# A post-norm layer with selected keys: attention scores by quads of heads from rounded halves, and a float32 projection

### What is the reference?

```python
# x: (2, 512, 256); 16 query heads and 4 key heads, each 16 wide; 64 keys are selected per sequence
imp = (gelu(x @ W1 + b1) @ W2 + b2)[..., 0]
_, idx = top_k(imp, 64); idx = sort(idx)
k, v = split(take_along_axis(x, idx) @ Wkv, 2)
q = rope(x @ Wq, arange(512)); k = rope(k, idx)
scores = einsum('bhld,bhkd->bhlk', q, repeat(k, 4)) * 16 ** -0.5
scores = where(idx > position, -1e9, scores)
attn = softmax(scores) * sigmoid(imp[idx])
x = layernorm(x + (attn @ repeat(v, 4)) @ Wo)
h = silu(x @ gate_w.T * gate_s) * (x @ up_w.T * up_s)      # 704 wide
x = layernorm(x + (h @ down_w.T) * down_s)
```

### Which lines change?

Queries are rounded to float32r by ScalarE (`query_high`) and their remainder is taken by GpSimd (`query_low`); both lie side by side for each quad of four heads, so that one 128x128 transpose puts the high part of a quad over its low part. That stack is the stationary of two float32r products of 256 columns: against the rounded keys on all 128 rows, and against the keys' remainder on 64 rows with zeros below. The bf16 mask product stays ahead of them. Key blocks are built by four VectorE passes and a subtraction, after a ScalarE copy that rounds the turned keys. The projection multiplies in float32 and its split into high and low parts is gone. Places of some buffers, the order of the early query work and the scratch of the weight sums (`low_sum`) are moved.

```diff
-        QR_BUFS = 4
+        QR_BUFS, ST_BUFS = 3, 3
-        qr = sb("qr", [P, QR_BUFS, D])
-        qT = sb("qT", [P, DC, NB * L])
+        qr = sb("qr", [P, 2, D])
+        qhl = sb("qhl", [P, QR_BUFS, QUADS, 2, QROWS], F32R)
+        stack_a = sb("stack_a", [P, ST_BUFS, QUADS, P], F32R)
-        QT_AT, NORM_LAG, OT_LAG, WO_LAG, LN_LAG = -3, 4, 5, 6, 6
+        QT_AT, HI_AT, NORM_LAG, OT_LAG, WO_LAG, LN_LAG = -2, -4, 4, 5, 6, 6
...
+            nc.gpsimd.memset(key_id.bitcast(F32), 0.0).then_inc(s_keyid, 1)
...
+            def query_low(g):
+
+                pool.wait_ge(s_qhi, g + 1)
+                pool.tensor_tensor(qhl[:, g % QR_BUFS, :, 1, :], qr[:, g % 2, :].rearrange("p (q d) -> p q d", d=QROWS),
+                                   qhl[:, g % QR_BUFS, :, 0, :].bitcast(F32), ALU.subtract).then_inc(s_qlo, 1)
...
-            for g in range(G):
-                rope(g)
-                if g == NT - 1:
-                    pool.wait_ge(s_wo_hi, 1)
-                    pool.tensor_tensor(wo_lo, wo[:, :, :], wo_hi.bitcast(F32), ALU.subtract).then_inc(s_wo_lo, 1)
-                    gu_low(0)
-                    gu_low(1)
...
+            rope(0)
+            query_low(0)
+            rope(1)
+            query_low(1)
+            rope(2)
+            query_low(2)
+            rope(3)
+            gu_low(0)
+            query_low(3)
+            gu_low(1)
+            rope(4)
+            for c in range(NT):
+                pick(c)
+            query_low(4)
+            rope(5)
+            gu_low(2)
+            query_low(5)
+            rope(6)
+            gu_low(3)
+            query_low(6)
+            norm1(0)
+            rope(7)
             for g in range(1, G):
+                if g == 2:
+                    query_low(G - 1)
...
             def take_qT(g):
                 act.wait_ge(s_qTp, g + 1)
-                act.activation(qT[:, :, tok(g)], oT_bank[:, 0:D].rearrange("p (c t) -> p c t", c=DC), ACT.Copy).then_inc(s_qT, 1)
+                if g >= ST_BUFS:
+                    act.wait_ge(s_scores, 2 * (g - ST_BUFS) + 2)
+                act.activation(stack_a[:, g % ST_BUFS, :, :], oT_bank[:, :].rearrange("p (q t) -> p q t", q=QUADS), ACT.Copy).then_inc(s_qT, 1)
+
+            def query_high(g):
+                act.wait_ge(s_qr, g + 1)
+                if g >= QR_BUFS:
+                    act.wait_ge(s_qTp, g - QR_BUFS + 1)
+                act.activation(qhl[:, g % QR_BUFS, :, 0, :], qr[:, g % 2, :].rearrange("p (q d) -> p q d", d=QROWS), ACT.Copy).then_inc(s_qhi, 1)
+
+            def keys_high(b):
+                act.wait_ge(s_kT, b + 1)
+                act.activation(khs[:, b, :], sel_bank[:, 0:QUADS * KS], ACT.Copy).then_inc(s_khs, 1)
...
             def key_blocks(b):
 
-                dve.wait_ge(s_kT, b + 1)
-                for c in range(DC):
-                    v.tensor_tensor(kblk[:, b, c, :, :],
-                                    sel_bank[:, c * KS:(c + 1) * KS].unsqueeze(1).to_broadcast([P, HH, KS]),
-                                    blk.unsqueeze(2).to_broadcast([P, HH, KS]), ALU.mult).then_inc(s_kblk, 1)
+                dve.wait_ge(s_khs, b + 1)
...
+                for half in range(DC):
+                    spread(kT, P, 2 * half, keys_a, s_ka)
+                    if half == 0:
+                        v.tensor_tensor(low, kT[0:QROWS, :], khs[0:QROWS, b, :].bitcast(F32), ALU.subtract).then_inc(s_klo, 1)
+                        dve.wait_ge(s_klo, b + 1)
+                    spread(low, QROWS, 2 * half, keys_b, s_kblk)
...
-                    v.tensor_tensor(oT_lo[:, g % 2, :, :], oT_bank[:, 0:D].rearrange("p (c t) -> p c t", c=DC),
-                                    oT[:, g % 2, :, :].bitcast(F32), ALU.subtract).then_inc(s_oTlo, 1)
...
             def qT_mm(g):
-                pe.wait_ge(s_qr, g + 1)
+                pe.wait_ge(s_qlo, g + 1)
...
-                two_transposes(oT_bank, qr[:, g % QR_BUFS, :], s_qTp)
+                for q in range(QUADS):
+                    last = nc.tensor.transpose(oT_bank[:, q * P:(q + 1) * P],
+                                               qhl[:, g % QR_BUFS, q, :, :].bitcast(F32).rearrange("p n d -> p (n d)"), ident)
+                last.then_inc(s_qTp, 1)
...
-                mm(score_bank(k)[:, :], qT[:, half, tok(g)], kblk[:, b, half, :, :], start=False, stop=True).then_inc(s_scores, 1)
+                outs = [score_bank(k)[:, q * QH * KS:(q + 1) * QH * KS] for q in range(2)]
+                pe.wait_ge(s_ka, DC * b + half + 1)
+                for q in range(2):
+                    mm(outs[q], stack_a[:, g % ST_BUFS, 2 * half + q, :], keys_a[:, b, 2 * half + q, :, :], start=False, stop=False)
+                    if q == 0:
+                        pe.wait_ge(s_kblk, DC * b + half + 1)
+                    last = mm(outs[q], stack_a[:, g % ST_BUFS, 2 * half + q, :], keys_b[:, b, 2 * half + q, :, :], start=False, stop=q == 1)
+                last.then_inc(s_scores, 1)
...
                 for c in range(DC):
-                    for wh in (wo_hi, wo_lo):
-                        mm(wo_bank[:, 0:D], oT[:, g % 2, c, :], wh[:, c, :], start=c == 0 and wh is wo_hi, stop=False)
-                pe.wait_ge(s_oTlo, g + 1)
-                for c in range(DC):
-                    last = mm(wo_bank[:, 0:D], oT_lo[:, g % 2, c, :], wo_hi[:, c, :], start=False, stop=c == DC - 1)
+                    last = mm(wo_bank[:, 0:D], oT[:, g % 2, c, :], wo[:, c, :], start=c == 0, stop=c == DC - 1)
                 last.then_inc(s_wo, 1)
...
             qkv_mm(NT + 1)
+            qT_mm(1)
+            qkv_mm(NT + 2)
...
             scores(0)
-            qT_mm(1)
+            qkv_mm(NT + 3)
             scores(1)
             imp_mm(1)
             for step in range(STEPS):
-                g = tile_at(step, QT_AT)
-                if g is not None and g > 1:
-                    qT_mm(g)
...
                 if step == KEYS_AT:
                     key_mm(1)
+                g = tile_at(step, QT_AT)
+                if g is not None and g > 1:
+                    qT_mm(g)
```

More of the change, by code:

```diff
@@ L25 @@
 COPIES = P // KS
+QUADS = KVH
+QH = H // KVH
+QROWS = QH * HD
 THETA = 10000.0
@@ L54 @@
 BLK_AT = HALFM_AT + 2
-ONE_AT = BLK_AT + HH
+ONE_AT = BLK_AT + QH
 CW = ONE_AT + 1
@@ L119, in layer_kernel @@
         ones = const[:, ONE_AT:ONE_AT + 1]
-        blk = const[:, BLK_AT:BLK_AT + HH]
+        blk = const[:, BLK_AT:BLK_AT + QH]
         identb = sb("identb", [P, KS], BF16)
@@ L133, in layer_kernel @@
         ks = sb("ks", [P, NB, KVH, HD])
-        krep = sb("krep", [P, NB, KVH, H // KVH, HD])
-        imp = krep[:, :, :, :, :].rearrange("p b k r d -> p (b k r d)")
-        kblk = sb("kblk", [P, NB, DC, HH, KS])
+        khs = hid_hi[:, NB + 1, :].rearrange("p (b n) -> p b n", b=NB)
+        key_mem = hid_lo[:, :, :].rearrange("p s t -> p (s t)")
+        KEYW = NB * QUADS * QH * KS
+        keys_a = key_mem[:, 0:KEYW].rearrange("p (b q h k) -> p b q h k", b=NB, q=QUADS, h=QH)
+        keys_b = key_mem[:, KEYW:2 * KEYW].rearrange("p (b q h k) -> p b q h k", b=NB, q=QUADS, h=QH)
         vblk = sb("vblk", [P, NB, KVH, 2, HD + 1])
         maskT = sb("maskT", [P, NB, L], BF16)
-        QR_BUFS = 4
+        QR_BUFS, ST_BUFS = 3, 3
         qraw = sb("qraw", [P, G, D])
@@ L151, in layer_kernel @@
         o = sb("o", [P, 2, D])
[L152 to L155, removed]
+        oT = sb("oT", [P, 2, DC, P])
         Y1_BUFS = 3
         y1 = sb("y1", [P, Y1_BUFS, D])
+        krep = y1[:, 0:2, :].rearrange("p n (k r d) -> p (n k) r d", k=KVH // 2, r=2 * QH)
+        imp = qraw[:, 0:2, :].rearrange("p n d -> p (n d)")
         st1 = sb("st1", [P, G, 6])
@@ L163, in layer_kernel @@
         idle = sb("idle", [P, 4])
-        warm = maskT[:, 0, :]
+        warm = ahead[:, 0, :]
         epsc = sb("epsc", [P, 1])
@@ L183, in layer_kernel @@
             sem(n) for n in ("l_early", "l_const", "l_qkv", "l_table", "l_x", "l_wo", "l_gu", "l_dw", "l_ds"))
-        names = """warm xhi xlo xhi1 xlo1 wqkv_hi wqkv_lo gu_hi gu_lo dw_hi dw_lo lo_sum flagp flag order row identb ones eps half hone h hT impb imp ownp impc iotap rank S2 eg eg1 gate
-            qkv qraw qc qs qr qTp qT selp sel kc ks krep kT kblk gatem vblk maskT
-            scores nmax sh pr prTp prT pv rden o oTp oT oTlo wo_hi wo_lo wo y1 st1 mv1 ve1 rs1 nm1 x1 x1Tp x1T x1lo
+        names = """warm xhi xlo xhi1 xlo1 wqkv_hi wqkv_lo gu_hi gu_lo dw_hi dw_lo lo_sum flagp flag order row identb keyid ones eps half hone h hT impb imp ownp impc iotap rank S2 eg eg1 gate
+            qkv qraw qc qs qr qhi qlo qTp qT selp sel kc ks krep kT khs ka klo kblk gatem vblk maskT
+            scores nmax sh pr prTp prT pv rden o oTp oT wo y1 st1 mv1 ve1 rs1 nm1 x1 x1Tp x1T x1lo
             gup sil hidf hhi hlo hlo_dve down z2 y2 y2_pool st2 mv2 sd2 rs2 nm2 x2 x2_last stored""".split()
         s = {n: sem("s_" + n) for n in names}
```

(117 more changed lines are left out.)

### What does the profiler show before the change?

The page is one execution under the profiler, slowest core; times in us unless marked ns, Lnnn a source line. Parts: engine busy times, 40 slices in busy tenths (PEclk is TensorE's granted clock), DMA queues, the critical chain, the costliest instruction groups (busy, mean ns, idle before and its releaser), DMA issues.

```text
span 112.0 us, 2018 instructions
## 1 busy us (share of the span) xinstructions
PE 103.4 (92%) x613; PEld 81.0 (72%) x613; DVE 80.6 (72%) x197; ACT 69.1 (62%) x146; POOL 69.2 (62%) x108
## 2 busy tenths in 40 slices
PE   5968999999999999999999999999979999999910
PEld 2213598666787787978787779998858797899910
DVE  4086665696898699988979796739634776479882
ACT  5005548269987653878687547675564645786870
POOL 7100889958999997999803123313888443699830
PEclk9999999999999999999999999999999999999997
DMA  2999985000000000000000000000000000000244
GB/s 73 225 342 396 411 302 222 0 0 0 6 3 0 0 6 6 0 0 0 0 0 0 6 0 0 0 6 3 0 0 0 0 6 0 0 3 6 96 138 141
DMA packets 3899, 6.71 MB, mean 60 GB/s; under 512 B 1328, under 2 KB 2736, under 8 KB 3632
## 3 DMA queue, kind: packets, MB, share of 16 engines
q1 hardware_dynamic: 3744, 6.43, 16.7%
q10 hardware_dynamic: 144, 0.14, 0.5%
HBM read 5.52 MB, written 1.05 MB: 59 GB/s over the span
## 4 chain that ended last, share of the span: by engine, by line
PE 76%; POOL 6%; DMA 5%; DVE 4%; issue 3%; ACT 3%; POOLq 0%; DVEq 0%; ACTq 0%
PE bank L961 12%; PE bank L984 11%; PE bank L1039 10%; PE bank L1028 9%; PE bank L898 7%; PE bank L968 6%; DMA xT_mem<-xT_dram 5%; PE bank L909 4%; PE bank L874 4%; PE bank L959 3%; PE bank L1005 3%; PE bank L938 2%; PE bank L884 2%; PE bank L1008 1%; POOL hid_hi L398 1%
## 5 line engine op out<-in xcount | busy, mean ns | idle before, releaser
L961 PE MATMUL bank<-kblk,qT 128*128 128x512 f32 x32 | 16.3, 592 | 0.0
L288 DVE SCALAR_TENSOR_TENSOR sh<-bank,early,pr 128x512 f32<-128x512 f32 (+1 forms) x12 | 9.0, 750 | 9.6 <-ACT pr L488 9.6
L984 PE MATMUL bank<-vblk,prT 128*128 128x34 f32 x128 | 15.7, 268 | 0.0
L984 PEld LDWEIGHTS bank<-vblk,prT 128*128 128x128 f32 x128 | 15.6, 192 | 0.2
L488 ACT ACTIVATE pr<-bank,early 128x512 f32<-128x512 f32 (+1 forms) x12 | 8.2, 685 | 9.7 <-PE bank L1039 9.7
L742 DVE TENSOR_REDUCE nmax<-bank 128x8 f32<-128x512 f32 x16 | 11.0, 685 | 3.1 <-PE bank L961 3.1
L553 ACT ACTIVATE prT<-bank 128x512 f32<-128x512 f32 x16 | 9.5, 594 | 5.6 <-PE bank L968 5.5
L968 PEld LDWEIGHTS bank<-const,pr 128*128 128x128 f32 x64 | 7.8, 141 | 6.9 <-issue 6.6
L398 POOL TENSOR_TENSOR hid_lo<-sh,hid_hi 128x512 fp32r<-128x512 f32 x7 | 9.0, 1297 | 6.1 <-ACT hid_hi L494 6.0
L567 ACT ACTIVATE pr<-sh 128x512 f32<-128x512 f32 x16 | 10.0, 627 | 4.5 <-DVE sh L746 4.5
L1028 PE MATMUL bank<-xT_hi,gu_hi 128*128 128x512 f32 x44 | 12.7, 406 | 0.0
(11 more groups left out here) (129 smaller groups left out, 258.8 us busy)
## 6 DMA issues: line engine op xcount, KB each, us to landing
ffn_mem<-gu_dram SPq DMA_DIRECT2D x1, 1408.0 KB, 8.5
xT_mem<-xT_dram SPq DMA_DIRECT2D x2, 512.0 KB, 5.9
xT_mem<-x_dram SPq DMA_DIRECT2D x1, 1024.0 KB, 4.7
out_dram<-ffn_mem SPq DMA_DIRECT2D x8, 128.0 KB, 1.7
ffn_mem<-dw_dram SPq DMA_DIRECT2D x1, 768.0 KB, 9.8
wqkv<-wqkv_dram SPq DMA_DIRECT2D x1, 384.0 KB, 5.8
wo<-wo_dram SPq DMA_DIRECT2D x1, 256.0 KB, 6.6
early<-early_dram ACTq DMA_DIRECT2D x1, 134.5 KB, 2.2
```

Source lines behind the costliest of these rows:

```text
L288: nc.vector.scalar_tensor_tensor(out=hidf[0:rows, n % 3, :], in0=up, scalar=us[0:rows, i:i + 1], in1=sil[0:rows, n % 2, :], op0=ALU.mult, ...
L961: mm(score_bank(k)[:, :], qT[:, half, tok(g)], kblk[:, b, half, :, :], start=False, stop=True).then_inc(s_scores, 1)
L984: last = mm(pv_bank[:, at:at + 2 * (HD + 1)], prT[:, k % 3, j, :], vblk[:, g // NT, kv, :, :], start=True, stop=True)
```

### How fast was the old version?

| what | value |
|---|---|
| median of 3 runs (lowest to highest) | 113.51 us (113.42 to 113.72) |
| the profiled execution: its own time; its span | 113.72 us; 112.0 us |
| TensorE matmul busy | 103.4 us (92%) |
| VectorE busy | 80.6 us (72%) |
| ScalarE busy | 69.1 us (62%) |
| GpSimd busy | 69.2 us (62%) |
| GpSimd, busy tenths in 40 slices | 7100889958999997999803123313888443699830 |
| chain that ended last, shares | PE 76%, POOL 6%, DMA 5%, DVE 4%, issue 3%, ACT 3% |
| mean granted TensorE clock | 0.993 |

### Did it help?

Change in run time: +8.6%.

The changed kernel takes 123.38 us (123.04 to 123.62), the kernel before beside it 113.62 us (113.42 to 113.87): slower by a factor of 1.0856, interval 1.0817 to 1.0894, or 9.8 us. The profiled execution took 123.2 us, its span is 121.4 us.

The account below looks back on a forecast made before the run. TensorE was taken to set the pace from 21 to 72 us: 5.8 us saved on scores, less 2.0 us transposes and 0.6 us projection, some 3.2 us; less 2.2 us waits, a 1.0 us gain: 112.5 us, range 110.4 to 115.2 us.

Parts of the forecast that it names:

- TensorE's gain of 3.2 us: On TensorE: scores save 5.8 us, less 2.0 us for extra query transposes and 0.6 us for the float32 projection.
- GpSimd's lateness of some 3 us: GpSimd's row: eight subtractions cost 5.9 us against 1.3 us work and 1.7 us wait removed; last query some 3 us later.
- the main forecast: Whole kernel: TensorE's 3.2 us less 2.2 us of waits, a gain of 1.0 us to 112.5 us.
- What waits for GpSimd: Near step 12: TensorE stalls as the last query comes some 3 us later; ScalarE's sum of the low half waits too.
- 2.2 us for all waits: Allowance for TensorE and ScalarE stalls behind GpSimd and longer VectorE key blocks, taken off TensorE's 3.2 us.
- Longer key blocks: VectorE, ahead of scores: two 0.68 us passes become four and a subtraction, twice; eight removed 0.42 us subtractions repay it elsewhere.
- The way to the slower side: Score stage: the ScalarE-GpSimd relay makes each query late, 1.0 us more, 114.5 us; chance of slower by over 0.3%: 0.33.

### Why was the prediction wrong?

The main cause of the 9.8 us is a relay through three engines that made GpSimd's row late, so that TensorE stood 4.3 us for the value blocks of the second sequence and then ran some of its work at a lower clock. By the trace it comes to a head on VectorE, whose key blocks for the second sequence take 2.9 us (43.6 to 46.5 us) where they took 1.3 us. ScalarE's exponential of step 7 waits 2.5 us for VectorE, which takes up its input only behind them. ScalarE's rounding of query 6 stands behind that, and GpSimd stands 3.4 us waiting for the rounding; the value blocks come behind all this in GpSimd's row. Moving that one rounding a step earlier, with all work kept, brought 123.38 us down to 117.54 us; leaving out all eight subtractions of the queries' low parts, and their waits with them, brought it only 1.1 us further, to 116.42 us. The relay also feeds itself: VectorE began those key blocks 2.6 us later than before (43.61 instead of 41.05 us), in part because GpSimd's picks of the selected keys, late already, ended at 38.7 instead of 35.0 us and TensorE multiplies them first. How much of ScalarE's 2.5 us comes from the longer key blocks and how much from their later start was not tried with all the work in place.

Point by point:

- **TensorE's gain of 3.2 us: right in its sum.** Scores were forecast at 0.5 us a half-tile and took 0.48 us where they had taken 0.86 us, so 16 halves save 6.1 us instead of 5.8 us. The four transposes of a tile took 0.44 us where nothing held them up (46.93 to 47.37 us), 0.2 us more than two had taken, where 0.25 us more were forecast. The projection was under-priced: 0.15 us more a tile, 1.2 us in all, instead of 0.6 us. None of this gain is seen in the time, because TensorE idled more than that.

- **GpSimd's lateness of some 3 us: the step that failed.** The forecast took 5.9 us of new subtractions on GpSimd less 3.0 us of removed work and wait. The subtractions did cost 5.8 us. But each also needs ScalarE to round first the query that GpSimd has rotated, and the waits for that, which the main forecast held at nothing, were 7.1 us in six places; the value blocks began 9.5 us later (60.79 us instead of 51.28 us). With query 6's rounding moved a step ahead, these waits fell to 3.7 us and the time by 5.8 us.

- **What waits for GpSimd: half right.** The forecast saw a stall near step 12, at the last query or at ScalarE's sum over the down weights' low half. It came in step 11, at the value blocks, behind seven of the eight subtractions in GpSimd's row; the forecast never named them. With the value blocks moved ahead, the stall did come at the last query, 2.8 us, and the time was 120.68 us.

- **2.2 us for all waits: the term that was mis-sized.** TensorE's wait for the value blocks alone took 4.3 us, and between 20 and 65 us TensorE was idle for 7.6 us where it had been idle for 0.1 us; the 3.3 us that lie elsewhere would by themselves cancel its gain of 3.2 us. What the wait did to the clock was not in the sum at all: the granted clock was 1.00 to 60 us and 0.57 and 0.75 in the next two stretches of 5 us, so part of the time at the 1.2 GHz level. With products added to fill the wait, which stayed, the clock stayed at 1.00 and the time was 120.52 us, 2.9 us less. The Trainium skill says of this in "TensorE: Matmul & The Clock Gate", section "What's actually happening", that "the default state is throttled, and activity releases the throttle"; the trace agrees, with the fall right behind the empty 4.3 us and none where they were filled.

- **Longer key blocks, paid back "elsewhere" by the eight subtractions that go from VectorE: right in the total, wrong in the cost.** VectorE's total is the same, 80.6 us before and after. But the 1.7 us added for the second sequence stand where ScalarE and then GpSimd wait behind them, and the saved 0.42 us a tile lie in other places. With the queries' low parts left out the kernel took 116.42 us; with the keys' low parts left out as well, 113.39 us.

- **The way to the slower side: the right mechanism at a tenth of its size.** The forecast named, as the way to a slower kernel, a relay of ScalarE's rounding and GpSimd's subtracting, but priced it by GpSimd's work alone, 1.0 us more than before, and put it second. That sum took off only the removed wait of 1.7 us and not the 1.3 us of removed work beside it, which the main forecast had counted; with both it would have come out 0.3 us faster. The work without the relay's waits is not the cost: the same work with that one wait gone is 5.8 us faster.

How the loss adds up: leaving out the queries' low parts takes back 7.0 us (the late row, its 4.3 us stop and the clock behind it), leaving out the keys' low parts as well takes back 3.0 us more (VectorE's longer key blocks, and the clock that fell behind them), and what remains is 0.5 us faster than the kernel before. With both gone TensorE was still busy for only 8.5 us of 10 between 30 and 40 us; of the idle time 1.0 us is one wait for VectorE's normalized output and 0.5 us one for its rotated keys. How much of TensorE's 3.2 us another order of the full work could bring out was not tried.

### What carries over to other kernels?

When work is added to an engine that hands results to another and takes them back, price the round trip, and follow the receiving engine's own row: what stands ahead of the small operation that answers, and what that waits for in turn. Then look at everything that stands behind the added work in the row, not only at its own product: here a 0.9 us operation for another stage stopped TensorE. On ScalarE a 0.41 us rounding whose input was ready at 47.2 us ran at 51.7 us, because two exponentials stood ahead of it in its row; the place of an operation can be worth more than its price. The Trainium skill says in "TensorE: Matmul & The Clock Gate", section "Architectural detail: the array is 16× 32×32, not 1× 128×128", that "ACT/DVE are strict FIFO; GPSIMD is per-Q7 strict FIFO"; the trace agrees for ScalarE with that rounding.

### What did the runs show of the hardware that was not expected?

The clock also fell without one long stop. With the queries' low parts left out, TensorE's longest single wait from 20 us on was 1.3 us, and it was busy for 3.83 of 5 us between 45 and 50 us; the next stretch was granted 0.66. With query 6 rounded a step earlier, it was busy for 3.82 and 4.17 us in two stretches of 5 us, from 50 to 60 us, and the clock stayed at 1.00. Of these two profiled executions, with about the same idle time, one kept its clock and one did not. Nor did the executions of one kernel agree: over the whole span the mean granted clock of the first kernel's four executions went from 0.974 (116.53 us) to 0.993 (114.89 us), and that of the second's six from 0.974 (117.73 us) to 0.997 (117.07 us).
